# Second product in matmuls of 512 columns, weight column sums taken by VectorE

### Which function is being tuned?

```python
# x: 8192 tokens x 4096, float32
x = x + layernorm(x) @ (weight * (block_sum(mask) > 0)).T        # blocks of 32 x 32
z = layernorm(x)
probs = softmax(z @ W_router.T)                                  # 8 experts
combine = top 2 of probs, divided by their sum, 0 elsewhere
hw = einsum('nd,erd->ner', z, A) * combine[:, :, None]           # rank 16
x = x + z @ W_base.T + b_base + einsum('ner,eor->no', hw, B) * 2
```

### What does the change do?

In the second product the two columns of ones are no longer multiplied: each step is two matmuls of 512 columns instead of three of 342. For the column sums, VectorE adds each weight tile over its 32 input tiles (`sum_weights`), splits the float32 result into two bf16 parts, and TensorE sums these over the partitions by two one-column matmuls into the third PSUM bank of the tile. `sum_weights` of tile 0 stands before the copy of the statistics rows, that of tile 1 before the product that makes `hwT`, that of tile j + 2 after the output of tile j. It waits for the column sum of the tile before it, since there is one buffer for the two parts. The first product keeps its form.

```diff
--- before.py
+++ after.py
@@ -56,6 +56,8 @@
         cb = e(nc.sbuf_tensor("cb", [128, 384], BF16))
         cf = e(nc.sbuf_tensor("cf", [128, 161], F32))
         sm = e(nc.sbuf_tensor("sm", [128, 64], F32))
+        wsum = e(nc.sbuf_tensor("wsum", [128, 128], F32))
+        wsp = e(nc.sbuf_tensor("wsp", [128, 2, 128], BF16))
         ps = e(nc.psum_tensor("ps", [128, 8, 512], F32))
 
         ones_b = cb[:, 0:128]
@@ -132,6 +134,8 @@
         sHw = e(nc.semaphore("gated_hidden_ready"))
         sV2 = e(nc.semaphore("ln2_var_ready"))
         sD2 = e(nc.semaphore("ln2_sd_ready"))
+        sWsp = e(nc.semaphore("weight_sums_split"))
+        sCs = e(nc.semaphore("column_sums_done"))
         sY = e(nc.semaphore("out_tile_ready"))
         sO = [e(nc.semaphore("out_even_stored")), e(nc.semaphore("out_odd_stored"))]
 
@@ -261,6 +265,30 @@
                 chained(v.scalar_tensor_tensor(tmp[:], mrb[:], cs[:, i % 2:i % 2 + 1], tmp[:],
                                                op0=ALU.mult, op1=ALU.add))
 
+            def sum_weights(j):
+                g = NT + j
+                v.wait_ge(sW[g % NWB], 16 * (g // NWB + 1))
+                if j >= 1:
+                    v.wait_ge(sCs, j)
+                chained(v.tensor_reduce(wsum[:], wb[:, g % NWB, :].rearrange("p (k o) -> p o k", o=128),
+                                        axis=AX.X, op=ALU.add))
+                chained(v.tensor_copy(wsp[:, 0, :], wsum[:]))
+                v.tensor_tensor(wsp[:, 1, :], wsum[:], wsp[:, 0, :], op=ALU.subtract).then_inc(sWsp, 1)
+
+            def read_out(j, bank):
+                i = NT + j
+                v.wait_ge(sT, i + 1)
+                chained(v.tensor_copy(cs[:, j % 2:j % 2 + 1], ps[:, l2_bank(j) + 2, 0:1]))
+                if j >= 1:
+                    v.wait_ge(sY, j)
+                v.tensor_tensor(tmp[:, 0:TOK].rearrange("p (b c) -> p b c", c=512),
+                                ps[:, bank:bank + 2, :],
+                                rb[:, 0:TOK].rearrange("p (b c) -> p b c", c=512),
+                                op=ALU.mult).then_inc(sEv, 1)
+                v.wait_ge(sEv, i + 1)
+                chained(v.scalar_tensor_tensor(tmp[:, 0:TOK], mrb[:, 0:TOK], cs[:, j % 2:j % 2 + 1],
+                                               tmp[:, 0:TOK], op0=ALU.mult, op1=ALU.add))
+
             def inv_sd(mean, dst_r, dst_m):
                 chained(v.reciprocal(dst_r, tmp[:, 0:TOK]))
                 chained(v.scalar_tensor_tensor(dst_m, mean, -1.0, dst_r,
@@ -292,6 +320,7 @@
                     reduce_half(2 * (i + 2))
                     reduce_half(2 * (i + 2) + 1)
 
+            sum_weights(0)
             v.wait_ge(sSt, NT)
             v.tensor_copy(lrow, ps[:, 6, :]).then_inc(sL, 1)
             v.wait_ge(sTk, 1)
@@ -342,7 +371,7 @@
             chained(v.tensor_tensor(tmp[:, 0:TOK], mbc, mbc, op=ALU.mult))
             v.tensor_tensor(rb[:, 0:TOK], rb[:, 0:TOK], tmp[:, 0:TOK],
                             op=ALU.subtract).then_inc(sV2, 1)
-            v.memset(hwT[:, TOK:XW], 0.0)
+            sum_weights(1)
             v.wait_ge(sCt, 1)
             v.tensor_tensor(hwT[:, 0:TOK].rearrange("p (b c) -> p b c", c=512),
                             thid.rearrange("p (b c) -> p b c", c=512), ps[:, 6:8, :],
@@ -350,11 +379,13 @@
             v.wait_ge(sD2, 1)
             inv_sd(mbc, rb[:, 0:TOK], mrb[:, 0:TOK])
             for j in range(NT):
-                read_tile(NT + j, l2_bank(j))
+                read_out(j, l2_bank(j))
                 if j >= 2:
                     v.wait_ge(sO[j % 2], 16 * (j // 2))
                 v.scalar_tensor_tensor(ost[j % 2], tmp[:, 0:TOK], bias[:, j:j + 1],
                                        x2T[:, j, 0:TOK], op0=ALU.add, op1=ALU.add).then_inc(sY, 1)
+                if j + 2 < NT:
+                    sum_weights(j + 2)
 
         def prog_tensor(t):
             def block_sums(i):
@@ -487,16 +518,21 @@
                                            start=(tt % 4 == 0), stop=(tt % 4 == 3),
                                            skip_group_check=True)
                         ins.then_inc(sCt, 1)
-                    for c in range(3):
-                        t.matmul(chunk(b, c), wb[:, g % NWB, 128 * kt:128 * (kt + 1)],
-                                 x2T[:, kt, CW * c:CW * (c + 1)],
+                    for c in range(2):
+                        t.matmul(ps[:, b + c, :], wb[:, g % NWB, 128 * kt:128 * (kt + 1)],
+                                 x2T[:, kt, 512 * c:512 * (c + 1)],
                                  start=(kt == 0), stop=False, skip_group_check=True)
+                t.wait_ge(sWsp, j + 1)
+                for h in range(2):
+                    ins = t.matmul(ps[:, l2_bank(j) + 2, 0:1], wsp[:, h, :], ones_b[:, 0:1],
+                                   start=(h == 0), stop=(h == 1), skip_group_check=True)
+                ins.then_inc(sCs, 1)
                 if j == 0:
                     t.wait_ge(sAB[1], 16)
                     t.wait_ge(sHw, 1)
-                for c in range(3):
-                    ins = t.matmul(chunk(b, c), bp_b[:, 128 * j:128 * (j + 1)],
-                                   hwT[:, CW * c:CW * (c + 1)], start=False, stop=True,
+                for c in range(2):
+                    ins = t.matmul(ps[:, b + c, :], bp_b[:, 128 * j:128 * (j + 1)],
+                                   hwT[:, 512 * c:512 * (c + 1)], start=False, stop=True,
                                    skip_group_check=True)
                 ins.then_inc(sT, 1)
```

### What did one profiled run look like?

One profiled execution on the slowest core, in us unless ns is written; L12 is line 12 of the kernel. 1 busy time (PEld: TensorE's weight loads), 2 busy tenths in 40 slices (PEclk: granted clock), 3 DMA queues, 4 the chain that ended last, 5 costly groups with the idle time before them and its releaser, 6 DMA issues.

```text
span 1058.3 us, 15154 instructions; the slowest of 8 cores (1055.4 to 1058.3 us)
## 1 busy us (share of the span) xinstructions
PE 986.2 (93%) x6688; PEld 634.8 (60%) x6688; DVE 497.7 (47%) x425; ACT 75.5 (7%) x75; POOL 54.1 (5%) x82
## 2 busy tenths in 40 slices
PE   0384899999999999999999999999999999999997
PEld 0142466666666666666665666666666666666664
DVE  2103778767777777787752732222222222222222
ACT  0354000000000000000001100000000000000000
POOL 3000000000000000000010000000000000000000
PEclk9998799999999999999999999999999999999999
DMA  9999799998999989899766145665556665556610
GB/s 206 237 166 167 194 205 204 222 222 224 218 202 216 224 222 223 201 211 223 181 111 117 36 93 112 120 119 92 104 106 118 120 111 93 105 112 119 120 41 40
DMA packets 36640, 162.91 MB, mean 154 GB/s; under 512 B 2912, under 2 KB 3168, under 8 KB 28384
## 3 DMA queue, kind: packets, MB, share of 16 engines
q0 software_dynamic: 22320, 77.86, 47.9%
q1 hardware_dynamic: 14256, 84.09, 24.0%
HBM read 223.02 MB, written 16.78 MB: 227 GB/s over the span
## 4 chain that ended last, share of the span: by engine, by line
PE 92%; DMA 4%; DVE 2%; another core or an unknown queue 1%; issue 0%; POOL 0%; ACT 0%; DVEq 0%; ACTq 0%; POOLq 0%
PE ps L381 43%; PE ps L491 43%; DMA xT<-x_in 4%; PE ps L439 1%; PE ps L498 1%; PE ps L410 1%; PE ps L389 1%; PE ps L374 1%; DVE rb L265 1%; DVE csw L235 0%; PE ps L366 0%; PE ps L452 0%; DVE tmp L261 0%; DVE xT L356 0%
## 5 line engine op out<-in xcount | busy, mean ns | idle before, releaser
L381 PE MATMUL ps<-xT,wb 128*128 128x342 bf16 x3072 | 468.1, 310 | 41.2 <-DMA xT<-x_in 24.9
L491 PE MATMUL ps<-x2T,wb 128*128 128x342 bf16 x3072 | 456.5, 308 | 0.0
L381 PEld LDWEIGHTS ps<-xT,wb 128*128 128x128 bf16 x3072 | 296.5, 98 | 204.4 <-issue 52.9
L491 PEld LDWEIGHTS ps<-x2T,wb 128*128 128x128 bf16 x3072 | 299.3, 97 | 151.6
L252 DVE COPY cs<-ps 128x1 f32<-128x1 f32 x64 | 10.1, 158 | 434.6 <-PE ps L498 315.3
L235 DVE TENSOR_REDUCE csw<-mst 128x64 bf16<-128x2048 int32 x64 | 143.3, 2278 | 20.9 <-DMA mst<-mask_in 20.9
L261 DVE SCALAR_TENSOR_TENSOR tmp<-mrb,cs,tmp 128x1026 f32<-128x1026 f32 x64 | 82.4, 1288 | 7.4 <-DVE tmp L257 0.9
L257 DVE TENSOR_TENSOR tmp<-ps,rb 128x1026 f32<-128x1026 f32 x64 | 78.5, 1227 | 0.3 <-issue 0.3
L248 DVE TENSOR_TENSOR wb<-wb,mb 128x4096 bf16<-128x4096 bf16 x32 | 73.4, 2293 | 5.5 <-DVE mb L241 5.5
L207 ACT ACTIVATE sq<-x2T 128x1024 bf16<-128x1024 bf16 x32 | 33.8, 1057 | 439.8 <-DVE x2T L287 439.8
L171 POOL DMA_DIRECT2D wb<-wta x32 | 23.0, 720 | 479.6 <-PE ps L381 479.2
(11 more groups left out here) (75 smaller groups left out, 135.1 us busy)
## 6 DMA issues: line engine op xcount, KB each, us to landing
mst<-mask_in SPq DMA_DIRECT2D x64, 1024.0 KB, 6.6
wb<-wta POOLq DMA_DIRECT2D x32, 1024.0 KB, 10.1
wb<-wtb POOLq DMA_DIRECT2D x32, 1024.0 KB, 12.0
y_out<-xT SPq DMA_DIRECT2D x32, 512.0 KB, 8.5
xT<-x_in POOLq DMA_DIRECT2D x8, 1024.0 KB, 60.2
mst<-at_in POOLq DMA_DIRECT2D x1, 1024.0 KB, 16.9
mst<-bp_in POOLq DMA_DIRECT2D x1, 1024.0 KB, 23.1
wr<-wr_in POOLq DMA_DIRECT2D x1, 256.0 KB, 19.8
```

The source lines that it names most:

```text
L381: ins = t.matmul(chunk(b, c), w[:, 128 * kt:128 * (kt + 1)], src[:, kt, CW * c:CW * (c + 1)], start=(kt == 0), stop=(kt == NT - 1), skip_g ...
L491: t.matmul(chunk(b, c), wb[:, g % NWB, 128 * kt:128 * (kt + 1)], x2T[:, kt, CW * c:CW * (c + 1)], start=(kt == 0), stop=False, skip_group_ ...
```

### How long did it take before?

| | before |
|---|---|
| time, median of 3 (range) | 1060.72 us (1060.1 to 1060.8) |
| profiled execution: its time, span of its slowest core | 1060.21 us, 1058.3 us |
| spans of the 8 cores | 1055.4 to 1058.3 us |
| TensorE busy in the span | 986.2 us (93%) |
| VectorE busy in the span | 497.7 us (47%) |
| chain that ended last | TensorE 92%, DMA 4%, VectorE 2% |
| matmuls of the first product (L381) | 3,072, busy 468.1 us |
| matmuls of the second product (L491) | 3,072, busy 456.5 us, idle before them 0.0 |

### Did it help?

Run time went up by 1.2%.

| | before | after |
|---|---|---|
| time, median of 4 (range) | 1060.41 us (1059.99 to 1060.8) | 1073.14 us (1072.35 to 1074.03) |
| ratio, 95% interval | 1 | 1.012 (1.0103 to 1.0138) |
| profiled execution: time, span | 1060.21, 1058.3 us | 1072.35, 1070.6 us |
| VectorE busy | 497.7 us | 741.8 us |

The change made the kernel 12.7 us slower. The forecast was 1067.5 us, 1062.5 to 1070: the direction held, the size lies above the range.

The account below looks back on a forecast made before the run. The prediction took TensorE's matmul pace to bound the second product: -4.6 us wide matmuls, +1.6 column matmuls, +6.4 stall make +3.4 us; with 3.4 us for the clock it predicted 1067.5 us, range 1062.5 to 1070.

Parts of the forecast that it names:

- the price of the reduction: VectorE's weight sums: 4,096 elements a partition priced at 4.47 us, from two reductions of 2,048.
- The stop at the end of tile 0: TensorE waits once for tile 1's sums: reduction 4.47 us, product 1.23 us, short operations 0.7 us; 6.4 us in all.
- The second stop: Not in the forecast: it named one stop and held VectorE's other new work, some 5 us a tile, mostly hidden.
- The clock: Behind the 6.4 us stall the granted clock falls to half, costing up to 4.4 us; 3.4 us taken.
- The wide matmuls: Second product: steps of one input tile go from 440.4 to 436 ns, saving about 4.6 us over 32 output tiles.
- The column matmuls: Second product: 64 new one-column matmuls on TensorE, 25 ns apart, give back 1.6 us.
- the load itself costs the product: Rival of the experiments: VectorE's 7 us in every tile and the column matmuls slow the whole second product; no chance given.

### Why the prediction had the direction right and the size wrong

**Main cause.** The change is slower because VectorE's weight sums of tiles 0 and 1 stop TensorE twice, once each, and the clock falls to half behind each stop: 9.1 us at the end of tile 0 and 1.8 us before the statistics, 10.9 us of waiting, and some 4.2 us of half clock. Against that stand some 4.6 us net that the rest of the second product gains (6.2 us by the wide matmuls, less 1.6 us for the column matmuls). With all sums still taken, but in two buffers and with those of tiles 0 and 1 in VectorE's idle time of the first product, neither stop was there, and the kernel took 0.9968 of the kernel before (0.9957 to 0.998) instead of 1.012 (1.0103 to 1.0138). The step of the forecast that failed is the price of the reduction, 4.47 us for what took 7.0 to 7.2 us: it made the one stop too short and hid the other.

**The stop at the end of tile 0: right place, wrong size.** The forecast saw that the sums of tile 1 wait for the column sum of tile 0 and stand ahead of the product that TensorE needs there, and put the stop at 6.4 us. It was 9.1 us. 2.5 of the 2.7 us between them are the step that priced the reduction: 4,096 bf16 elements a partition were priced as two reductions of 2,048 int32 elements, 4.47 us, and took 6.98. In the row that gave the price the elements of one sum lie next to each other; in the new reduction they lie 128 elements apart. With the same reduction over neighbouring elements it took 4.42 us, TensorE stopped for 6.5 us, and the kernel took 1.0056 of the kernel before (1.0041 to 1.0071). On the 1060.4 us that the changed kernel was compared with, that is 1066.3 us: with the price that it assumed, the forecast of 1067.5 us was close. In part that is luck. The same terms as the traces show them (-6.2 + 1.6 + 6.5 + 2.3, and 0.3 at the last tile) make +4.5 us, where the forecast had +6.8: it took 1.6 us too little for the saving and 1.1 us too much for the clock. Of the 5.9 us lost (4.3 to 7.5) some 1.4 us are not accounted for. The Trainium skill says in "SBUF — State Buffer", at "Door 1: The DMA port swizzle", that each access which crosses to a new 16-byte line of SBUF pays a penalty, so that bf16 can be strided for free up to 8 elements. The direction agrees (128 apart: 7.16 us, next to each other: 4.42 us); the size of the penalty only the run shows. No other distance was run, so where it begins is not shown here.

**The second stop: left out.** The forecast said that the other sums mostly hide, and put them at nothing. Those of tile 0 stand ahead of the copy of the statistics rows, where VectorE had been idle for 4.98 us. A sum of 4.4 us with its two short operations ends about there, and in the run over neighbouring elements TensorE didn't stop; one of 7.1 us ends 2.7 us later, and TensorE stopped for 1.8 us, with a fall of the clock behind it that cost 1.7 us more (16 matmuls in 5.33 us for 3.65). The same wrong price, at a second place, cost 3.5 us. The stop is not the only thing that lets the clock fall there: without it the fall was seen on one of the eight cores before the change, and on none to four of them in four other kernels; with it, on all eight.

**The clock: right, and somewhat too dear.** The forecast expected the granted clock to fall in the stop and stay at half for a while after it, and took 3.4 us. It fell 3.9 us into the stop and was at half for some 4.6 us of work. The last two matmuls of tile 0 and the 64 of tile 1 took 1.01 and 16.13 us for 0.59 and 14.07: 2.5 us.

**The wide matmuls: right sign, too small.** Two matmuls of 512 columns for three of 342 were to save 4.6 us. With the wide matmuls and no sums at all a tile took 14.35 us for 14.54, 6.2 us in all, and the kernel 0.9938 of the kernel before (0.9921 to 0.9955). The matmuls of 512 columns had been timed from 16 of them, 218 ns each; in the tile it is 217.5 ns ((14.08 - 0.38) / 63, from a tile's 64), and 1,056 steps multiply what is left out.

**The column matmuls: right.** 1.6 us were forecast for 64; a tile with them took 0.05 us longer than one without, 1.6 us.

**The sum and its rest.** -6.2 + 1.6 + 9.1 + 2.5 + 1.8 + 1.7 + 0.3 for the last tile's reading, which now waits for its column first, make +10.8 us of the 12.7 us between the medians. In the two traces 1.1 us more lie ahead of everything that the change touches, in the first product, where cores differ by as much in one run. The remaining 1 us or so isn't settled; that the half clock lasts longer on some cores than on the one that was slowest in the trace would add to it (on another core of the same execution the float32 matmuls and hidden values behind the stop took some 1.5 us longer; with only the sums of tile 1 moved, they cost the slowest core 3 us more), but how much of it does wasn't tried.

**That the load itself costs the product: ruled out.** VectorE's busy time rose from 498 to 742 us, and a tile with its sum took 14.39 us, 0.05 us more than one without sums or column matmuls, on all eight cores; in the changed kernel itself tiles 2 to 30 took the same 14.40 us. Two runs seemed to speak for it: with one or both sums moved inside the stage the kernel took 1.0052 and 1.0008 of the kernel before, more than a removed stop of 9.1 us should leave. There the stop had only moved: the sum stood ahead of the reciprocal that the reading of tile 0 needs, tile 2 waited 2.7 us for the PSUM bank that tile 0 had used, and on 14 of the 16 cores of the two runs its matmuls took 15.4 to 15.8 us for 14.07, as the clock had fallen again.

### What carries over to other kernels?

Price a reduction from a row with the same distance between its elements, and not by the count alone: here 32 elements 128 apart cost 1.6 times what neighbours cost. When work goes to an engine that has time on average, look at the first and last rounds of the stage: each place where the other engine waits for that engine, and what the new work stands ahead of, decides, and a sum that hides in 30 tiles can cost all of its gain in two. A stop of a few microseconds also costs the clock behind it, so move the work to where its engine waits anyway, and give it a second buffer where it would otherwise wait for the first; moved only a few lines down, the stop came back at the next reader.

### What did the runs show of the hardware?

- A sum over 32 bf16 elements that lie 128 elements apart ran at 1.75 ns an element (7.16 us for 4,096), over neighbours at 1.08 ns (4.42 us), nearly the same as over neighbouring int32 elements (4.47 us for two times 2,048). The Trainium skill, in "VectorE: DVE Perf Modes", section "The perf-mode tier table", gives `tensor_reduce` a single mode, 1x, for bf16 and float32 alike. For neighbours the runs agree as far as they go, with bf16 at the pace of int32 though an element is half as long; a float32 reduction of this size wasn't run.
- Short stops mostly cost clock. Behind an idle stretch of 1.8 us TensorE ran at half clock for some 3 us on all eight cores. On most of them not at once: on the slowest the granted clock was 1.00 for the float32 matmuls that came first and 0.51 behind them. Behind one of 2.7 us it ran some 3 us at half clock on 14 of the 16 cores of two runs; two cores lost nothing. Ahead of the 1.8 us it had worked without a gap for hundreds of microseconds, ahead of the 2.7 us for tens.
- At the float32 matmuls the clock could also fall where TensorE had no wait: on one of the eight cores before the change, on four in the kernel without any sums, on two with both sums moved, on one with two buffers, on none with the reduction over neighbours. What decides which cores isn't shown.
- In the first stage of the kernel before, the clock was still at half for 8.8 us after work had come back from a wait of 16.3 us (7.9 us of them busy); behind the stop of 9.1 us it was for some 4.6 us.
